# A recurrence step of six VectorE operations, squares folded on GpSimd, and a new order of VectorE's calls

## What was changed

The step on VectorE has six operations. ScalarE adds the one under each sigmoid. The tile `z` holds tanh, exponential, c and n side by side, so that one multiplication of 2 x 2 x 2 elements a row makes the four products `i*g`, `i*exp`, `f*c` and `f*n`, and one addition makes c and n. In iterations with steps (`beside_steps`) POOL adds the upper half of each head's 64 squares onto the lower half, twice, and VectorE sums the 16 that are left. The order of VectorE's calls between its steps is another one; the order of TensorE's and ScalarE's calls is not changed. The diff is cut to its core: new semaphores, `squares_k` and `fold_k`, which are the same for k, and the larger memset of `z` are left out.

```diff
@@ -375,6 +375,20 @@
 ROWS_KEPT = counted(lambda g: pair_place(g)[2] == SPAN - 1, PAIRS_IN)
 
 
+def beside_steps(n):
+
+    return FIRST_ITERATION < n // 2 + 1 <= FIRST_ITERATION + (FIRST_SLOT + T) // STEPS_AN_ITERATION
+
+
+FOLDS = 2
+FOLDED = counted(beside_steps, TILES)
+
+
+def left_of(n):
+
+    return DH >> FOLDS if beside_steps(n) else DH
+
+
 def newton_runs(n):
 
     return NEWTON * (n if n < TILES else TILES + (n - TILES) // 2)
@@ -538,7 +553,7 @@
         last.then_inc(s.s_done, 1)
         pe.wait_ge(s.tg_ready, k + 1)
         for x in strips:
-            last = pe.matmul(ge[x, at + B:at + 2 * B], c.Weg[:, x], c.ge[:, 0, :], start=False, stop=True, skip_group_check=True)
+            last = pe.matmul(ge[x, at + B:at + 2 * B], c.Weg[:, x], c.z[:, 0, 0, :], start=False, stop=True, skip_group_check=True)
         last.then_inc(s.e_done, 1)
 
     def project_q(n, h):
@@ -916,29 +931,23 @@
             fill(0)
             return
         t, i = divmod(k, P)
-        sums, sigmas, rn = d[:, SUMS:SUMS + 6], d[:, SIGMAS:SIGMAS + 6], d[:, RN:RN + B]
-        ig = d[:, IG:IG + 2 * B].rearrange("p (a b) -> p a b", b=B)
-
-        def both(a):
-            return a.unsqueeze(1).to_broadcast([P, 2, B])
+        sigmas, rn = d[:, SIGMAS:SIGMAS + 6], d[:, RN:RN + B]
 
         if k == 0:
             dve.wait_ge(s.zeroed, 2)
         if i == 0 and t >= 2:
             dve.wait_ge(s.y_added, t - 1)
-        dve.wait_ge(s.es_ready, k + 1)
-        dve.tensor_scalar(sums, c.es[:, :], 1.0, None, ALU.add).then_inc(s.plus_one, 1)
         dve.wait_ge(s.plus_one, k + 1)
-        dve.reciprocal(sigmas, sums).then_inc(s.gates_ready, 1)
+        dve.reciprocal(sigmas, c.sums[:, :]).then_inc(s.gates_ready, 1)
         dve.wait_ge(s.gates_ready, k + 1)
-        dve.tensor_tensor(c.fcn[:, :, :], c.cn[:, :, :], both(sigmas[:, B:2 * B]), ALU.mult)
         dve.wait_ge(s.ex_ready, k + 1)
-        dve.tensor_tensor(ig, c.ge[:, :, :], both(sigmas[:, 0:B]), ALU.mult).then_inc(s.ig_done, 1)
-        dve.wait_ge(s.ig_done, k + 1)
-        dve.tensor_tensor(c.cn[:, :, :], ig, c.fcn[:, :, :], ALU.add).then_inc(s.c_done, 1)
+        dve.tensor_tensor(parts[:, :, :, :], c.z[:, :, :, :], sigmas[:, 0:2 * B].rearrange("p (q b) -> p q b", b=B).unsqueeze(2).to_broadcast([P, 2, 2, B]),
+                          ALU.mult).then_inc(s.parts_done, 1)
+        dve.wait_ge(s.parts_done, k + 1)
+        dve.tensor_tensor(c.z[:, 1, :, :], parts[:, 0, :, :], parts[:, 1, :, :], ALU.add).then_inc(s.c_done, 1)
         dve.wait_ge(s.c_done, k + 1)
-        dve.reciprocal(rn, c.cn[:, 1, :])
-        dve.tensor_tensor(c.oc[:, :], c.cn[:, 0, :], sigmas[:, 2 * B:], ALU.mult).then_inc(s.rn_done, 1)
+        dve.reciprocal(rn, c.z[:, 1, 1, :])
+        dve.tensor_tensor(c.oc[:, :], c.z[:, 1, 0, :], sigmas[:, 2 * B:], ALU.mult).then_inc(s.rn_done, 1)
         dve.wait_ge(s.rn_done, k + 1)
         dve.tensor_tensor(c.h[t % 2][:, :, i], c.oc[:, :], rn, ALU.mult).then_inc(s.h_ready, 1)
         j = (k + 2) // AHEAD
@@ -986,18 +995,24 @@
     def squares_q(n):
         if not tile_ok(n):
             return
-        dve.wait_ge(s.q_sq, n + 1)
+        if beside_steps(n):
+            dve.wait_ge(s.q_folded, FOLDS * (FOLDED[n]))
+        else:
+            dve.wait_ge(s.q_sq, n + 1)
         if n:
             dve.wait_ge(s.newton, newton_runs(n - 1) + 1)
-        dve.tensor_reduce(c.ssq[:, 0:HEADS], heads(sq[:, 0:INNER]), AX.X, ALU.add).then_inc(s.q_ssq, 1)
+        dve.tensor_reduce(c.ssq[:, 0:HEADS], heads(sq[:, 0:INNER])[:, :, 0:left_of(n)], AX.X, ALU.add).then_inc(s.q_ssq, 1)
 
     def squares_k(n):
...
@@ -1201,51 +1216,51 @@
         rotate_q(i - 2, 0)
         step()
         rotate_q(i - 2, 1)
-        residual(i - 5)
         step()
         row_sums(i - 4)
         invert(i - 4)
         step()
+        residual(i - 5)
         squares_q(i - 2)
         step()
         rotate_k(i - 2, 0)
         step()
         rotate_k(i - 2, 1)
+        step()
         statistics(f - 3)
-        step()
         y_statistics(f - 1)
         squares_k(i - 2)
         step()
         norms(i - 2, 0)
         norms(i - 2, 1)
+        step()
+        rotate_q(i - 1, 0)
+        step()
+        rotate_q(i - 1, 1)
         y_root(f - 1, 0)
         step()
-        rotate_q(i - 1, 0)
-        step()
-        rotate_q(i - 1, 1)
-        step()
+        largest(i - 3)
+        step()
+        centre(i - 3, 0)
+        centre(i - 3, 1)
         y_root(f - 1, 1)
-        largest(i - 3)
-        step()
-        centre(i - 3, 0)
+        step()
+        squares_q(i - 1)
+        normalise(f - 3)
         y_normalise(f - 1)
-        centre(i - 3, 1)
-        normalise(f - 3)
-        step()
-        squares_q(i - 1)
-        b_statistics(f - 1)
         step()
         residual(i - 4)
         rotate_k(i - 1, 0)
+        b_statistics(f - 1)
         step()
         b_root(f - 1, 0)
-        b_root(f - 1, 1)
-        b_normalise(f - 1)
         rotate_k(i - 1, 1)
         step()
         row_sums(i - 3)
         invert(i - 3)
         squares_k(i - 1)
+        b_root(f - 1, 1)
+        b_normalise(f - 1)
         step()
         norms(i - 1, 0)
         norms(i - 1, 1)
@@ -1274,7 +1289,7 @@
             return
         at = INPUTS + k // AHEAD % 2 * 4 * AHEAD + 4 * (k % AHEAD)
         act.wait_ge(s.g_done, k + 1)
-        act.activation(c.ge[:, 0, :], ge[:, at:at + B], ACT.Tanh).then_inc(s.tg_ready, 1)
+        act.activation(c.z[:, 0, 0, :], ge[:, at:at + B], ACT.Tanh).then_inc(s.tg_ready, 1)
 
     def recur(k):
         if k < 0:
@@ -1284,10 +1299,12 @@
         at, to = INPUTS + j % 2 * 4 * AHEAD + 4 * r, INPUTS + j % 2 * 6 * AHEAD + 6 * r
         act.wait_ge(s.s_done, k + 1)
         act.activation(c.es[:, :], sb[:, to:to + 3 * B], ACT.Exp, scale=-1.0).then_inc(s.es_ready, 1)
+        act.wait_ge(s.es_ready, k + 1)
+        act.activation(c.sums[:, :], c.es[:, :], ACT.Identity, bias=c.ones[:, 0:1]).then_inc(s.plus_one, 1)
         act.wait_ge(s.e_done, k + 1)
         if k:
-            act.wait_ge(s.ig_done, k)
-        act.activation(c.ge[:, 1, :], ge[:, at + B:at + 2 * B], ACT.Exp).then_inc(s.ex_ready, 1)
+            act.wait_ge(s.parts_done, k)
+        act.activation(c.z[:, 0, 1, :], ge[:, at + B:at + 2 * B], ACT.Exp).then_inc(s.ex_ready, 1)
         if (k + 2) % AHEAD == 0 and j + 1 < CHUNKS:
             act.wait_ge(s.ex_ready, k + 1)
             fill(j + 1)
@@ -1664,6 +1681,28 @@
         pool.tensor_tensor(t1, t1, c.rnorm[:, HEADS:2 * HEADS].unsqueeze(2).to_broadcast([P, HEADS, DH]),
                            ALU.mult).then_inc(s.k_scaled, 1)
 
+    def fold_q(n):
+        if not tile_ok(n) or not beside_steps(n):
+            return
+        x, past = heads(c.sq[:, 0:INNER]), FOLDS * (FOLDED[n] - 1)
+        pool.wait_ge(s.q_sq, n + 1)
+        for i in range(FOLDS):
+            w = DH >> i + 1
+            if i:
+                pool.wait_ge(s.q_folded, past + i)
+            pool.tensor_tensor(x[:, :, 0:w], x[:, :, 0:w], x[:, :, w:2 * w], ALU.add).then_inc(s.q_folded, 1)
...
@@ -1724,17 +1763,21 @@
         add_h(f)
         norm_q(i - 3)
         norm_k(i - 3)
+        fold_q(i - 2)
         add_q(i - 2)
         shift_rows(f - 3)
         norm_probs(i - 4, 0)
         move_k(i - 2)
         norm_probs(i - 4, 1)
+        fold_k(i - 2)
         add_k(i - 2)
         norm_q(i - 2)
+        fold_q(i - 1)
         add_q(i - 1)
         norm_k(i - 2)
         add_y(f - 1)
         shift(i)
+        fold_k(i - 1)
         add_k(i - 1)
         shift(i + 1)
         norm_probs(i - 3, 0)
@@ -1970,8 +2013,8 @@
         c.fstat, c.astat, c.ystat, c.bstat = (sb(x, [P, GROUP, 6]) for x in ("fstat", "astat", "ystat", "bstat"))
         c.Weg = sb("Weg", [P, P])
         c.h = [sb(f"h{i}", [P, B, P]) for i in range(2)]
-        c.ge, c.es, c.oc = sb("ge", [P, 2, B]), sb("es", [P, 3 * B]), sb("oc", [P, B])
-        c.cn, c.fcn = sb("cn", [P, 2, B]), sb("fcn", [P, 2, B])
+        c.z, c.parts = sb("z", [P, 2, 2, B]), sb("parts", [P, 2, 2, B])
+        c.es, c.sums, c.oc = sb("es", [P, 3 * B]), sb("sums", [P, 3 * B]), sb("oc", [P, B])
         c.bank = ps("banks", [P, 8 * 512])
         with nc.Block() as block:
             @block.sync
```

More of the change, by code:

```diff
@@ L447, in __init__ @@
         self.q_sq, self.k_sq, self.q_prod, self.k_prod = sem("q_sq"), sem("k_sq"), sem("q_prod"), sem("k_prod")
+        self.q_folded, self.k_folded = sem("q_folded"), sem("k_folded")
         self.q_ssq, self.k_ssq, self.newton = sem("q_ssq"), sem("k_ssq"), sem("newton")
@@ L476, in __init__ @@
         self.tg_ready, self.es_ready, self.ex_ready = sem("tg_ready"), sem("es_ready"), sem("ex_ready")
-        self.plus_one, self.gates_ready, self.ig_done, self.c_done, self.rn_done, self.h_ready = (
-            sem("plus_one"), sem("gates_ready"), sem("ig_done"), sem("c_done"), sem("rn_done"), sem("h_ready"))
+        self.plus_one, self.gates_ready, self.parts_done, self.c_done, self.rn_done, self.h_ready = (
```

(35 more changed lines are left out.)

## What the kernel has to compute

```python
def step(carry, inp):
    h, c, n = carry
    xi_t, xf_t, xg_t, xo_t = inp
    i_t = jax.nn.sigmoid(xi_t + h @ Wih)
    f_t = jax.nn.sigmoid(xf_t + h @ Wfh)
    g_t = jnp.tanh(xg_t + h @ Wgh)
    o_t = jax.nn.sigmoid(xo_t + h @ Woh)
    c_t = f_t * c + i_t * g_t
    n_t = f_t * n + i_t * jnp.exp(g_t @ Weg + beg)
    h_t = o_t * (c_t / n_t)
    return ((h_t, c_t, n_t), h_t)
```

## Where the time went without the edit

| | before |
|---|---|
| time, median of 3 runs | 5163.46 us (5162.13 to 5171.67) |
| the profiled execution's own time | 5163.14 us |
| its span | 5161.3 us |
| PE busy | 4635.3 us (90%) |
| DVE busy | 4434.7 us (86%) |
| ACT busy | 2938.2 us (57%) |
| POOL busy | 2391.1 us (46%) |

### One profiled run, no edit

The page is one execution under the profiler, slowest core; times in us unless marked ns, Lnnn a source line. Parts: engine busy times, 40 slices in busy tenths (PEclk is TensorE's granted clock), DMA queues, the critical chain, the costliest instruction groups (busy, mean ns, idle before and its releaser), DMA issues. The chain is left out here.

```text
span 5161.3 us, 205574 instructions
## 1 busy us (share of the span) xinstructions
PE 4635.3 (90%) x83379; PEld 2823.6 (55%) x83380; DVE 4434.7 (86%) x14688; ACT 2938.2 (57%) x7179; POOL 2391.1 (46%) x2240
## 2 busy tenths in 40 slices
PE   5999999999999999988899999999889999997878
PEld 3555555555555555555555555555555555554454
DVE  5888888899989999999999898999888888885847
ACT  3666666655555565555556555655556666664040
POOL 5666666534434444433344444444336666663000
PEclk7999999999999999999999999999999999998988
DMA  3111011100000000000000000000010000100000
GB/s 128 36 38 37 11 40 45 35 7 30 20 22 17 21 20 18 30 7 23 7 30 21 21 20 18 30 7 30 7 35 22 29 31 20 32 8 11 2 9 12
DMA packets 106829, 127.31 MB, mean 25 GB/s; under 512 B 55014, under 2 KB 87480, under 8 KB 98872
## 3 DMA queue, kind: packets, MB, share of 16 engines
q1 hardware_dynamic: 105788, 114.34, 6.9%
q10 hardware_dynamic: 124, 0.03, 0.0%
HBM read 91.28 MB, written 23.07 MB: 22 GB/s over the span
## 5 line engine op out<-in xcount | busy, mean ns | idle before, releaser
L1640 POOL TENSOR_TENSOR t<-t 128x1024 f32<-128x1024 f32 x192 | 454.2, 2366 | 886.3 <-DVE t L962 886.3
L1647 POOL TENSOR_TENSOR t<-t 128x1024 f32<-128x1024 f32 x192 | 453.5, 2362 | 845.9 <-DVE t L962 845.9
L614 PE MATMUL banks<-Wvo,xq 128*32 128x512 f32 x6144 | 820.4, 602 | 4.1 <-ACT Vw L1354 2.1
L1277 ACT ACTIVATE ge<-banks 128x2 f32<-128x2 f32 x1024 | 176.3, 172 | 809.7 <-PE banks L531 808.6
L1354 ACT COPY Vw<-banks 128x512 f32<-128x512 f32 x768 | 450.0, 586 | 315.0 <-PE banks L614 309.6
L1655 POOL TENSOR_TENSOR t<-t,rnorm 128x1024 f32<-128x1024 f32 x192 | 365.5, 1904 | 411.6 <-DVE rnorm L94 409.3
L957 DVE TENSOR_TENSOR t<-banks,rl 128x1024 f32<-128x1024 f32 x384 | 468.2, 1219 | 73.3 <-ACT sq L1309 46.9
L531 PE MATMUL banks<-h,lent 128*32 128x64 f32 (+7 forms) x8192 | 328.1, 231 | 212.4 <-DVE h L943 206.5
L531 PEld LDWEIGHTS banks<-h,lent 128*32 128x32 f32 x8192 | 171.0, 108 | 616.4 <-DVE h L943 579.7
L1335 ACT COPY KT<-banks 64x512 f32<-64x512 f32 x768 | 445.4, 580 | 42.6 <-PE banks L579 29.7
L962 DVE TENSOR_TENSOR t<-banks,rl 128x1024 f32<-128x1024 f32 x384 | 466.2, 1214 | 0.0
(11 more groups left out here) (345 smaller groups left out, 10064.7 us busy)
## 6 DMA issues: line engine op xcount, KB each, us to landing
Wqk<-in_L_ffn_Wqkv SPq DMA_DIRECT2D x24, 1024.0 KB, 5.1
Wvo<-wvo_kept SPq DMA_DIRECT2D x18, 1024.0 KB, 5.5
rl<-tables SPq DMA_DIRECT2D x24, 512.0 KB, 3.6
W<-in_L_ffn_W SPq DMA_DIRECT2D x24, 341.0 KB
tables<-tables SPq DMA_DIRECT2D x6, 1024.0 KB, 8.4
wvo_kept<-Wvo SPq DMA_DIRECT2D x6, 1024.0 KB, 6.0
v_kept<-Vw SPq DMA_DIRECT2D x24, 256.0 KB, 2.4
Vw<-v_kept SPq DMA_DIRECT2D x24, 256.0 KB, 2.6
```

The lines of the kernel that those rows point to most:

```text
L614: last = pe.matmul(vp[WIN * hq:WIN * hq + WIN, :], c.xq[n % 4][:, WIN * w:WIN * w + WIN], c.Wvo[stage % 2][:, hq, :], start=True, stop=True)
L1640: pool.tensor_tensor(t1, t1, t2[:, :], ALU.add).then_inc(s.q_sum, 1)
L1647: pool.tensor_tensor(t1, t1, t2[:, :], ALU.add).then_inc(s.k_sum, 1)
```

## Measured

Change in run time: +9.6%.

| | before | after |
|---|---|---|
| time, median | 5165.57 us (5162.13 to 5171.67, 4 runs) | 5662.23 us (5656.30 to 5666.86, 4 runs) |
| ratio to before | | 1.0959, 95% interval 1.0940 to 1.0978 |
| span of the profiled execution | 5161.3 us | 5665.0 us |
| DVE busy | 4434.7 us | 4509.2 us |
| POOL busy | 2391.1 us | 2792.5 us |

The kernel became slower by about 497 us. The page of after gives the busy times of the span and, for the groups that matter, line, engine, operation, out<-in, count | busy time, mean of one | idle time before them and what ended it.

What follows compares the result with a forecast made beforehand. The prediction took VectorE to bound the kernel while the recurrence runs, with TensorE close. Of about 9 us saved in a pair's 57, about 5 come through, 49 times: 250 us, giving 4915 us, range 4810 to 5020.

Steps and rivals of the forecast that it cites:

- That is 0.26 us a step: VectorE's recurrence step: 0.19 us from the add of one plus 0.07 from merging two products, 5.5 us a pair.
- I expect no longer chain: ScalarE's add of one, between exponential and reciprocal, which was waiting there anyway, was to leave the chain no longer.
- 0.19 us from the add: VectorE's step: taking the add of one off VectorE saves 0.19 us, from its start to the reciprocal's.
- VectorE gives up about 9 us in 57, about 5 come through: Per pair with 21 steps: VectorE saves about 9 us of 57; TensorE, being close, lets about 5 through, 49 times.
- the 350 estimated: VectorE's sum of squares, reading a quarter: from 1.19 us to some 0.35, 3.4 us for a pair's four.
- The new order evens out VectorE's slots: Order of VectorE's calls between steps: evens out its slots while TensorE's order stays; no separate size given.
- The way to slower that was named: VectorE's sums wait for POOL's in-order folds: 10 us a pair lost against 9 saved, about 5210 us; slower 0.04.

## Looking back

### Why the prediction was wrong

The prediction was 4915 us, a gain of 250; measured was 5662 us, a loss of 497.

**The main cause.** The change put both operands of the addition that makes c and n into SBUF. In the trace of the changed kernel such an addition doesn't finish beside an operation of POOL: all 482 that started beside one ended only when that operation ended, in one instance 1.61 us after the start, where the addition needs 0.16 by itself. Its mean went from 162 to 609 ns, 0.447 us in each of 1024 steps, 458 us in all, and it lies on the chain from one h to the next. Reading the same data as one operand, by a reduction, took it back to 162 ns and the kernel from 5662 to 5180 us. Moving one operand from PSUM to SBUF in the otherwise unchanged kernel before took it to 530 ns and that kernel from 5166 to 5580 us. The Trainium skill says this in "SBUF — State Buffer", section "Who interferes with whom": a VectorE instruction with two SBUF inputs contends with a GpSimd instruction that reads SBUF, one with at most one SBUF input doesn't, outside the modes that use two ports. The traces agree on both counts: 609 and 530 ns with two SBUF operands, 162 with one.

**The step that failed: "That is 0.26 us a step".** The prediction took 0.26 us off VectorE in every step, 0.19 for the add of one and 0.07 for the two products that become one. That sum counted the operations that disappear and took for granted that those which stay keep their times. It put the hold of the addition at nothing, and that hold cost 0.447 us a step, more than the 0.26 saved. It never asked where the operands had gone. The diff shows it: of the addition's two operands before, `ig` lay in PSUM columns and `fcn` in SBUF; after, both lie in the SBUF tile `parts`. The price could be read before the change, too. In some of the normalisations beside the steps VectorE multiplies `gr` by itself, both operands in SBUF and 4 elements a row like the addition; in the trace of before this took 0.16 us at the least and 1.03 us in the mean of 16, for example

```profile
2254.16 1.90 POOL L1664 TENSOR_TENSOR t<-t,rnorm 128x1024 f32<-128x1024 f32 x1
2254.25 1.83 DVE L92 TENSOR_TENSOR gt<-gr 128x4 f32<-128x4 f32 x1
```

where it ends at 2256.08 and POOL's operation at 2256.06.

**"I expect no longer chain", and 0.19 us from the add.** The add of one was to cost nothing on ScalarE. Even without the hold the step was mis-sized: with the six operations alone (the reduction in place of the addition, no folds, the old order of calls) the kernel gained 55 us, not 266. The reason is the chain from h through TensorE and ScalarE back to the next h, called the round here. It did get longer. In steps in which VectorE waits for ScalarE, one of before and the same one with the six operations alone read:

```profile
1993.92 0.16 DVE L943 TENSOR_TENSOR h<-oc,banks 128x2 f32<-128x2 f32 x1
...
1994.82 0.18 ACT L1286 ACTIVATE es<-banks 128x6 f32<-128x6 f32 x1
1995.03 0.17 DVE L930 TENSOR_SCALAR banks<-es 128x6 f32<-128x6 f32 x1 [0.34 <-ACT es L1286]
...
1995.23 0.20 DVE L932 RECIPROCAL banks<-banks 128x6 f32<-128x6 f32 x1
...
1996.20 0.16 DVE L943 TENSOR_TENSOR h<-oc,banks 128x2 f32<-128x2 f32 x1
```

```profile
1975.66 0.16 DVE L952 TENSOR_TENSOR h<-oc,banks 128x2 f32<-128x2 f32 x1
...
1976.56 0.18 ACT L1301 ACTIVATE es<-banks 128x6 f32<-128x6 f32 x1
1976.77 0.30 ACT L1303 ACTIVATE sums<-es,ones 128x6 f32<-128x6 f32 x1
...
1977.10 0.20 DVE L941 RECIPROCAL banks<-sums 128x6 f32<-128x6 f32 x1 [0.67 <-ACT sums L1303]
...
1977.99 0.16 DVE L952 TENSOR_TENSOR h<-oc,banks 128x2 f32<-128x2 f32 x1
```

From the start of the exponential to that of the reciprocal it was 0.41 us with VectorE's add and is 0.54 with ScalarE's, whose own record is 0.30 us long. From the reciprocal to h two operations fewer save 0.08. The round went from 2.28 to 2.33 us, and the 48 rounds in which VectorE has least to do besides, one a pair, show the same 0.05 us in the median. Where VectorE has more to do, the saving shows. A step of before and one of the changed kernel with the reduction alone put in, each beside one operation of 1.22 us:

```profile
2006.43 0.16 DVE L943 TENSOR_TENSOR h<-oc,banks 128x2 f32<-128x2 f32 x1
2006.51 1.22 DVE L957 TENSOR_TENSOR t<-banks,rl 128x1024 f32<-128x1024 f32 x1
...
2008.81 0.16 DVE L943 TENSOR_TENSOR h<-oc,banks 128x2 f32<-128x2 f32 x1
```

```profile
2047.00 0.16 DVE L952 TENSOR_TENSOR h<-oc,banks 128x2 f32<-128x2 f32 x1
2047.08 1.22 DVE L971 TENSOR_TENSOR t<-banks,rl 128x1024 f32<-128x1024 f32 x1
2048.45 0.20 DVE L941 RECIPROCAL banks<-sums 128x6 f32<-128x6 f32 x1 [0.15 <-ACT sums L1303]
...
2049.34 0.16 DVE L952 TENSOR_TENSOR h<-oc,banks 128x2 f32<-128x2 f32 x1
```

From h to h it is 2.38 us before and 2.34 with the reduction: the reciprocal of the gates starts 1.45 us after the start of h's operation, where it started 1.41 us after it when VectorE made the add itself, right behind its operation of 1.22 us (2007.84 against 2006.43). Moving the add off VectorE shortens only those rounds in which VectorE has enough other work between two steps. Step by step through the two traces, before and six operations alone: in the 533 rounds with less than 1.3 us of such work the round got longer, by 0.04 us in the mean; in the 490 with more it got shorter, by 0.16. Together that is 56 us, and the run gave 55.

**"VectorE gives up about 9 us in 57, about 5 come through".** Shorter sums and the shorter step together were to take 9 us of a pair's 57 off VectorE, and TensorE was to let 5 of them through. The sum of squares fell to 381 and 414 ns, close to the 350 estimated. But adding the folds to the six operations changed nothing (5116 against 5110 us), and VectorE's wait for ScalarE's sums rose from 62.5 to 112.6 us in 1000. The prediction saw that TensorE was close; it overrated what was left between TensorE, ScalarE and VectorE. By the busy time before, 5 us less of 57 would have needed, as an estimate, 457.59 x 57/52 or 502 us of TensorE in every 500. From 1200 to 1700 us TensorE was busy for 457.59 us of 500 before and for 468.20 with reduction, folds and old order: there the gain was about 2%. Over the whole run that kernel gained 50 us, about 1 us for each of 49 pairs where 5 were forecast.

**"The new order evens out VectorE's slots".** It cost 64 us (5116 to 5180 us). The order put VectorE's normalisations for the start of the second pass later, while TensorE kept its order and waited for them: from 2200 to 2700 us 22.6 us instead of 1.4 in four waits, and over the whole run 74.9 us for the normalised rows `bxn` and `yxn` instead of 15.5. Those 59 us are most of the 64.

**The way to slower that was named**, VectorE's sums waiting in line for POOL's folds, is not what happened: without the folds the kernel still took 5644 us. POOL was the right engine, but it held VectorE through where an operation reads its operands, not through the order of its work.

The parts, put in one after the other, add up in this way: six operations without the hold -55, folds +6 (nothing that the intervals tell apart), new order +64, the hold +482, together +497 us. In another order they share differently: beside the hold the folds cost 18 us (5644 to 5662). Of the 482 us the addition's own time explains 458. What made up the other 24 was not separated; the lower clock below is a candidate.

### What to carry to other kernels

Before counting the operations that a change removes, look where the operands of the ones that stay come to lie: here a small VectorE addition with two SBUF operands beside a busy GpSimd cost nearly four times its length (609 against 162 ns), while one operand in PSUM, or one operand read by a reduction, left it alone. The count of operands isn't all: in the trace of before an int32 operation on `gv` with one SBUF operand (128x4) was held in the same way, up to 1.78 us where the shortest took 0.17. Such a hold shows as busy time with an odd mean, not as a wait, so compare the mean of an operation with that of others of its shape. In a loop that runs round several engines, work taken off one engine is worth only what the round gets shorter (55 us here, where the sum of operations said 266).

### What the hardware showed that was not expected

POOL's operations aren't slowed by the contention in these traces: the addition on POOL of 128x1024 took 2366 and 2362 ns on average for q and k before, and 2360 and 2357 ns after. In this case it is the small VectorE operation, starting later, that waits.

The granted clock of TensorE fell in after, though TensorE's own work was unchanged. Windows of after (start and end, length, busy time and instructions of PE, PEld, DVE, ACT and POOL, granted clock as a share of full speed, DMA share, GB/s):

```profile
2025.40:2028.10 2.70, 2.68 (x48) 1.06 (x48) 1.54 (x9) 1.62 (x5) 2.29 (x4) 0.50 0.00 0
2031.60:2036.00 4.40, 4.00 (x121) 2.74 (x120) 2.75 (x12) 3.21 (x10) 2.37 (x1) 0.99 0.02 6
1200.00:3700.00 2500.00, 2024.92 (x45922) 1274.59 (x45914) 2011.48 (x6624) 1390.41 (x4560) 1175.75 (x1102) 0.94 0.06 17
```

From 2025.40 us the clock was 0.50, the lower of its two levels (1.2 GHz), and from 2031.60 us it was back at 0.99. In the four microseconds before, TensorE's matmuls stood still for 1.46 us (up to 2022.83) and again for 0.68 us (up to 2025.42), both times waiting for the new h. Over the whole stretch from 1200 to 3700 us the mean was 0.94, and 0.99 before. At the lower level a block of eight matmuls of 512 columns took 1.93 us (at 2026.28), at the higher one 1.08 us (at 2031.62). Over that stretch the three kernels with the hold have 0.94 to 0.96, the four without it 0.98 to 0.99. So the lower clock goes with the hold, and a wait on VectorE's side may cost TensorE more than the wait itself; no run changed the clock alone, so how much is not shown.
